# One ring of three PSUM banks for everything that ScalarE copies out

### What does this kernel compute?

```python
def _pna_forward(x, adj, W_pre, b_pre, W_post, b_post):
    n = adj.shape[1]
    h_i = jnp.broadcast_to(x[:, :, None, :], (x.shape[0], n, n, x.shape[-1]))
    h_j = jnp.broadcast_to(x[:, None, :, :], (x.shape[0], n, n, x.shape[-1]))
    h_mod = jnp.einsum('bnme,ed->bnmd', jnp.concatenate([h_i, h_j], -1), W_pre) + b_pre
    deg = adj.sum(-1)
    deg_safe = jnp.maximum(deg, 1.0)[..., None]
    mask = (adj > 0)[..., None]
    mean = jnp.einsum('bnm,bnmd->bnd', adj, h_mod) / deg_safe
    s2 = jnp.einsum('bnm,bnmd->bnd', adj, h_mod * h_mod)
    std = jnp.sqrt(jax.nn.relu(s2 / deg_safe - mean * mean) + EPS)
    mx = jnp.max(jnp.where(mask, h_mod, -NEG_BIG), axis=2)
    mn = jnp.min(jnp.where(mask, h_mod, NEG_BIG), axis=2)
    m = jnp.concatenate([mean, mx, mn, std], axis=-1)
    log_deg = jnp.log(deg + 1.0)[..., None]
    amp = m * (log_deg / AVG_D_LOG)
    att = m * (AVG_D_LOG / jnp.maximum(log_deg, EPS))
    m_cat = jnp.concatenate([x, m, amp, att], axis=-1)
    return jnp.einsum('bne,ed->bnd', m_cat, W_post) + b_post
# the layer's output: _layernorm(x + _pna_forward(x, ...))
```

### What does the change do?

All banks that ScalarE reads, except `ps_main`, become one ring of three banks, `ps_ring`. They are handed out in the order in which ScalarE copies them; `USES[kind][i]` is the place of use i of a kind in that order. One semaphore, `s_copied`, counts the copies and replaces seven. A bank is taken when the use three places before it has been copied. The q rows, which VectorE reads, get a bank of their own, `ps_q`. ScalarE's order follows TensorE's: the adj copy moves behind the hot copy in slot 0, the copy of the neighbour sums behind the hot copy in slot 1, and the z copy ahead of the table copy in slot 4; on TensorE the second half of z moves ahead of the table transposes in slot 4.

```diff
+ADJ_SLOT, SUM_SLOT, X_SLOT, Z_SLOTS, PQ_SLOT, Q_SLOT = 0, 1, 2, (3, 4), 5, 6
+RING = 3
...
+def scratch_uses():
+    order = []
+    for s in range(B + 4):
+        at = batches(s)
+        for f in range(FILLS):
+            if "M" in at and f == 0:
+                order.append(("msT", at["M"]))
+            if "Q" in at and f in T_SLOTS:
+                order.append(("tabT", TFILLS * at["Q"] + T_SLOTS.index(f)))
+            if "Q" in at:
+                order.append(("hot", FILLS * at["Q"] + f))
+            if "P" in at and f == ADJ_SLOT:
+                order.append(("adjT", at["P"]))
+            if "Q" in at and f == SUM_SLOT:
+                order.append(("uv", at["Q"]))
+            if "P" in at and f == X_SLOT:
+                order.append(("xT", at["P"]))
+            if "Z" in at and f == Z_SLOTS[0]:
+                order.append(("z", at["Z"]))
+            if "P" in at and f == PQ_SLOT:
+                order.append(("pq", at["P"]))
...
-        ps_hot = [ctx.enter_context(nc.psum_tensor(f"ps_hot{i}", [P, 2, N], F32)) for i in range(2)]
-        ps_a = ctx.enter_context(nc.psum_tensor("ps_a", [P, 4 * P], F32))
-        ps_b = ctx.enter_context(nc.psum_tensor("ps_b", [P, 4 * P], F32))
+        ps_ring = [ctx.enter_context(nc.psum_tensor(f"ps_ring{i}", [P, 4 * P], F32)) for i in range(RING)]
+        ps_q = ctx.enter_context(nc.psum_tensor("ps_q", [P, 4 * P], F32))
...
+        def copied(kind, count):
+            return 0 if count <= 0 else USES[kind][min(count, len(USES[kind])) - 1] + 1
+        def bank(kind, i):
+            return ps_ring[USES[kind][i] % RING]
...
+            def take_bank(kind, i):
+                wait(pe, s_copied, USES[kind][i] - RING + 1)
...
             def adj_transposes(b, c):
                 wait(pe, s_adj[c % 2], half(b, c))
-                wait(pe, s_pq, b)
-                wait(pe, s_tabT, TFILLS * (b - 1))
+                take_bank("adjT", b)
...
             def q_rows(b, c):
-                wait(pe, s_xT, b + 1)
-                wait(pe, s_uv, b)
-                wait(pe, s_z, b - 2)
+                wait(pe, s_copied, copied("xT", b + 1))
+                wait(pe, s_tab, TAB * b)
...
             def hot_rows(b, c, f):
-                wait(pe, s_hot, FILLS * b + f - 1)
+                take_bank("hot", FILLS * b + f)
...
             def table_transposes(b, c, f):
                 wait(pe, s_lower, H * b + (1 if 4 * (f + 1) <= RH else H))
-                if "P" in has:
-                    if f == 0:
-                        wait(pe, s_xT, b + 2)
-                    elif f == 1:
-                        wait(pe, s_pq, b + 2)
-                wait(pe, s_tabT, TFILLS * b + f - (1 if at(b, 0) else 0))
+                take_bank("tabT", TFILLS * b + f)
...
             def neighbour_sums(b, c):
-                wait(pe, s_adjT, b + 1)
-                wait(pe, s_pq, b + 1)
-                wait(pe, s_tab, TAB * (b + 1))
-                wait(pe, s_msT, b)
+                wait(pe, s_copied, copied("adjT", b + 1))
+                wait(pe, s_copied, copied("pq", b + 1))
+                take_bank("uv", b)
...
                     if "P" in has and f == Q_SLOT:
                         q_rows(p, c)
+                    if "Z" in has and f == Z_SLOTS[1]:
+                        z_nodes(n, c - 3, 1)
                     if "Q" in has and f in T_SLOTS:
-                        table_transposes(q, c - 1, T_SLOTS.index(f), has)
+                        table_transposes(q, c - 1, T_SLOTS.index(f))
...
                         msT_copy(m, c - 2)
-                    if "P" in has and f == 0:
+                    if "Z" in has and f == Z_SLOTS[1]:
+                        z_copy(n, c - 3)
+                    if "Q" in has and f in T_SLOTS:
+                        tableT_copy(q, c - 1, T_SLOTS.index(f))
+                    if "Q" in has:
+                        hot_copy(q, c - 1, f)
+                    if "P" in has and f == ADJ_SLOT:
                         adjT_copy(p, c)
-                    if "Q" in has and f == 1:
+                    if "Q" in has and f == SUM_SLOT:
...
                         uv_copy(q, c - 1)
-                    if "Q" in has and f in T_SLOTS:
-                        tableT_copy(q, c - 1, T_SLOTS.index(f))
-                    if "Q" in has:
-                        hot_copy(q, c - 1, f)
-                    if "P" in has and f == 2:
+                    if "P" in has and f == X_SLOT:
                         xT_copy(p, c)
-                    if "Z" in has and f == 4:
-                        z_copy(n, c - 3)
```

More of the change, by code:

```diff
@@ L69, with batches @@
 assert 2 ** TREE == N
+def batches(s):
+    return {n: s - i for i, n in enumerate("PQMZY") if 0 <= s - i < B}
+def scratch_uses():
[19 more added lines that the diff above has]
+                order.append(("pq", at["P"]))
+    uses = {}
+    for k, (kind, i) in enumerate(order):
+        uses.setdefault(kind, []).append(k)
+        assert len(uses[kind]) == i + 1
+    return uses
+USES = scratch_uses()
 def constants():
@@ L181, in pna_layer @@
         s_round = sem("round_in_psum")
-        s_adjT = sem("adjT_ready")
-        s_xT = sem("xT_ready")
+        s_copied = sem("scratch_banks_copied")
         s_p = sem("p_ready")
[L186 to L189, removed]
         s_std = sem("std_ready")
-        s_msT = sem("msT_ready")
         s_acc0 = sem("acc_started")
-        s_z = sem("z_copied")
         s_sq = sem("sumsq_ready")
@@ L224, in at @@
             return isinstance(s, int) and s == n
-        def table_ps(b, f):
-            return ps_main[0][:, 0].rearrange("p a n -> p (a n)") if at(b, 0) and f % 2 else ps_a
+        def copied(kind, count):
+            return 0 if count <= 0 else USES[kind][min(count, len(USES[kind])) - 1] + 1
+        def bank(kind, i):
+            return ps_ring[USES[kind][i] % RING]
         def steps(eng, one_step):
             for s in range(B + 4):
-                one_step(s, s % 4, "".join(n for i, n in enumerate("PQMZY") if 0 <= s - i < B))
+                one_step(s, s % 4, batches(s))
         x_rows = x.rearrange("b (p t) d -> b p t d", t=H)
@@ L319, in adj_transposes @@
                 wait(pe, s_adj[c % 2], half(b, c))
-                wait(pe, s_pq, b)
-                wait(pe, s_tabT, TFILLS * (b - 1))
+                take_bank("adjT", b)
                 for k in range(H):
                     for t in range(H):
-                        last = pe.transpose(ps_a[:, (k * H + t) * P:(k * H + t + 1) * P],
+                        last = pe.transpose(bank("adjT", b)[:, (k * H + t) * P:(k * H + t + 1) * P],
                                             adj_in[c % 2][:, t, k::H], ident[:])
@@ L329, in x_transposes @@
                 wait(pe, s_x[c % 2], half(b, c))
-                wait(pe, s_adjT, b + 1)
+                take_bank("xT", b)
                 pe.sem_inc(s_go_x, 1)
                 for t in range(H):
-                    last = pe.transpose(ps_a[0:D, t * P:(t + 1) * P], x_in[c % 2][:, t, :], ident[:])
+                    last = pe.transpose(bank("xT", b)[0:D, t * P:(t + 1) * P], x_in[c % 2][:, t, :], ident[:])
                 last.then_inc(s_xT_ps, 1)
             def q_rows(b, c):
-                wait(pe, s_xT, b + 1)
@@ L338, in q_rows @@
-                wait(pe, s_uv, b)
-                wait(pe, s_z, b - 2)
-                pe.matmul(ps_b[:, 0:H * PAD], w_qq[:], xT[c % 4][0:D].rearrange("d t m -> d (t m)"),
+                wait(pe, s_copied, copied("xT", b + 1))
+                wait(pe, s_tab, TAB * b)
+                pe.matmul(ps_q[:, 0:H * PAD], w_qq[:], xT[c % 4][0:D].rearrange("d t m -> d (t m)"),
                           start=True, stop=True).then_inc(s_q_ps, 1)
             def pq_nodes(b, c):
-                wait(pe, s_xT, b + 1)
@@ L345, in pq_nodes @@
-                wait(pe, s_tabT, TFILLS * (b - 1) + 1)
+                wait(pe, s_copied, copied("xT", b + 1))
+                take_bank("pq", b)
                 for t in range(H):
-                    last = pe.matmul(ps_a[:, t * P:(t + 1) * P], xT[c % 4][:, t, 0:P], w_pq[:], start=True, stop=True)
+                    last = pe.matmul(bank("pq", b)[:, t * P:(t + 1) * P], xT[c % 4][:, t, 0:P], w_pq[:], start=True, stop=True)
                 last.then_inc(s_pq_ps, 1)
             def hot_rows(b, c, f):
-                wait(pe, s_hot, FILLS * b + f - 1)
+                take_bank("hot", FILLS * b + f)
@@ L352, in hot_rows, with table_transposes @@
+                to = bank("hot", FILLS * b + f)
                 for r in range(2 * f, 2 * f + 2):
-                    last = pe.matmul(ps_hot[(c + f) % 2][:, r % 2, :], sign[:, r % RH, :], mask[c % 2][:, r // RH, :],
+                    last = pe.matmul(to[:, r % 2 * N:(r % 2 + 1) * N], sign[:, r % RH, :], mask[c % 2][:, r // RH, :],
                                      start=True, stop=True)
                 last.then_inc(s_hot_ps, 1)
-            def table_transposes(b, c, f, has):
```

(96 more changed lines are left out.)

### What did one profiled run look like?

The page is one execution under the profiler, slowest core; times in us unless marked ns, Lnnn a source line. Parts: engine busy times, 40 slices in busy tenths (PEclk is TensorE's granted clock), DMA queues, the critical chain, the costliest instruction groups (busy, mean ns, idle before and its releaser), DMA issues.

```text
span 654.8 us, 13469 instructions
## 1 busy us (share of the span) xinstructions
PE 579.2 (88%) x4419; PEld 413.3 (63%) x4419; DVE 597.7 (91%) x713; ACT 518.5 (79%) x1130; POOL 457.0 (70%) x625
## 2 busy tenths in 40 slices
PE   4788999988999999999999999999999999999874
PEld 2556666665666666666666666666666666666653
DVE  2789999998999999999999999999999999999984
ACT  3668888888888888888888888888888888888831
POOL 3848989977567876766678767666786676668711
PEclk9679899998999999999999999999999999999975
DMA  7542002000000000000000000000000000000000
GB/s 228 187 150 73 29 5 89 26 26 25 22 10 21 26 25 26 25 26 21 6 26 26 26 26 25 25 21 6 25 27 26 26 25 25 6 2 6 5 5 13
DMA packets 20119, 23.12 MB, mean 35 GB/s; under 512 B 3412, under 2 KB 11732, under 8 KB 20052
## 3 DMA queue, kind: packets, MB, share of 16 engines
q1 hardware_dynamic: 20052, 22.26, 11.1%
HBM read 20.15 MB, written 2.10 MB: 34 GB/s over the span
## 4 chain that ended last, share of the span: by engine, by line
PE 51%; DVE 38%; issue 8%; ACT 2%; SPq 1%; DMA 0%; POOL 0%; DVEq 0%; POOLq 0%
DVE acc L629 33%; PE ps_main L400 16%; PE ps_hot L353 9%; PE ps_a L367 5%; PE ps_b L379 4%; PE ps_b L425 3%; PE ps_b L421 3%; PE ps_b L422 3%; PE ps_a L347 2%; PE ps_b L340 2%; DVE table L619 2%; PE ps_a L324 2%; PE ps_b L410 1%; DVE deg L652 1%; PE ps_a L333 1%
## 5 line engine op out<-in xcount | busy, mean ns | idle before, releaser
L629 DVE TENSOR_TENSOR acc<-ps_main,acc 128x1024 f32<-128x1024 f32 x384 | 468.4, 1220 | 30.8 <-PE ps_main L400 16.6
L496 ACT ACTIVATE hot<-ps_hot,hot_bias 128x512 fp32r<-128x512 f32 x416 | 282.1, 688 | 8.6 <-PE ps_hot L353 8.6
L400 PE MATMUL ps_main<-hot,tableT 64*128 64x256 f32 x1664 | 213.2, 336 | 29.0 <-DVE acc L629 23.5
L400 PEld LDWEIGHTS ps_main<-hot,tableT 64*128 64x128 f32 x1664 | 126.9, 189 | 115.2 <-issue 57.9
L502 ACT ACTIVATE tableT<-ps_a 128x512 fp32r<-128x512 f32 (+1 forms) x221 | 125.1, 566 | 57.4 <-PE ps_a L367 50.2
L353 PE MATMUL ps_hot<-mask,sign 128*128 128x256 bf16 x832 | 166.9, 283 | 1.4 <-ACT sign L559 0.7
L787 POOL TENSOR_TENSOR parts<-table,parts 128x832 fp32r<-128x832 f32 x64 | 134.5, 2101 | 5.2
L367 PE MATMUL ps_a<-ident_r,parts 128*128 128x128 f32 x820 | 109.2, 254 | 25.0 <-ACT tableT L502 11.5
L367 PEld LDWEIGHTS ps_a<-ident_r,parts 128*128 128x128 f32 x820 | 82.8, 141 | 67.4 <-issue 62.0
L805 POOL TENSOR_TENSOR result<-y_out,rstd 128x128 f32<-128x128 f32 x32 | 12.8, 399 | 124.8 <-DVE rstd L646 124.8
L619 DVE TENSOR_TENSOR table<-table,ps_b 128x52 f32<-128x52 f32 (+2 forms) x192 | 82.9, 433 | 15.8 <-PE ps_b L340 15.5
(11 more groups left out here) (89 smaller groups left out, 638.8 us busy)
## 6 DMA issues: line engine op xcount, KB each, us to landing
adj_in<-in_adj_dram SPq DMA_DIRECT2D x32, 256.0 KB, 2.7
adj_all<-in_adj_dram SPq DMA_DIRECT2D x8, 1024.0 KB, 5.4
x_in<-in_x_dram SPq DMA_DIRECT2D x32, 64.0 KB, 1.8
out_dram<-result SPq DMA_DIRECT2D x32, 64.0 KB, 1.5
sign_f<-in_sign_dram SPq DMA_DIRECT2D x1, 832.0 KB, 4.4
w_ms<-in_L_gnn_W_post_dram SPq DMA_DIRECT2D x2, 48.0 KB
w_mx<-in_L_gnn_W_post_dram SPq DMA_DIRECT2D x2, 48.0 KB
w_fold<-in_L_gnn_W_post_dram SPq DMA_DIRECT2D x2, 48.0 KB
```

What stands on the lines that cost most here:

```text
L400: last = pe.matmul(ps_main[(c + f) % 2][:, j, r % 2, :], tableT[c % 2][rows, r, :], hot[c % 2][rows, r, :], start=True, stop=True)
L496: nc.scalar.activation(hot[c % 2][:, 2 * f:2 * f + 2, :], ps_hot[(c + f) % 2][:], ACT.Relu, bias=hot_bias[:, 0:1]).then_inc(s_hot, 1)
L629: nc.vector.tensor_tensor(a, ps_main[(c + r) % 2][:], a, ALU.max).then_inc(s_acc, 1)
```

### How long did it take before?

| | |
|---|---|
| time before, median of 3 runs | 657.51 us (656.62 to 659.41) |
| time of the profiled execution | 656.63 us |
| its span | 654.8 us |
| TensorE (PE) busy | 579.2 us, 88% |
| VectorE (DVE) busy | 597.7 us, 91% |
| ScalarE (ACT) busy | 518.5 us, 79% |
| GpSimd (POOL) busy | 457.0 us, 70% |
| VectorE round, `acc` from `ps_main` (L629) | 384 of 1220 ns; idle before them 30.8 us, 16.6 of it until the look-up matmul L400 |
| ScalarE copy of hot rows (L496) | 416 of 688 ns |
| ScalarE copy of table transposes (L502) | 221, mean 566 ns |
| TensorE table transposes (L367) | idle before them 25.0 us, 11.5 of it until the copy L502 |

### What happened to the run time?

The edit cost 4.4% of the run time.

| | before | after |
|---|---|---|
| time, median (4 runs each, same chip) | 657.60 us (656.62 to 659.41) | 685.78 us (684.12 to 692.61) |
| ratio, 95% interval | | 1.0445 (1.037 to 1.052) |
| span of the profiled execution | 654.8 us | 684.8 us |
| mean granted clock of TensorE | 0.962 | 0.919 |
| PE, DVE, ACT busy | 579.2, 597.7, 518.5 us | 615.6, 594.7, 518.4 us |

The account below looks back on a forecast made before the run. Each 18.8 us batch was taken as bound by TensorE, then VectorE. Over about 30 batches, 7.5 us plus perhaps 1 to 2 of new waits, with 1 to 2 perhaps back at the start, gave 665 us, range 659 to 670.

Parts of the forecast that it names:

- The removed table waits: Table transposes' waits for the previous copy, 11.5 us in all, lie where VectorE carries the chain; removing them gains nothing.
- The neighbour sums: Their first weights wait for slot 0's hot copy inside TensorE's stretch: some 0.25 us per batch, 7.5 us over about 30.
- The pq matmuls: In slot 5 they may wait up to 0.1 us more for the first table bank's copy; perhaps 1 to 2 us.
- The start: The start of the kernel may give 1 to 2 us back.
- The strongest other way: Removed table waits do hold up rounds; without all 11.5 us, 646 us. Chance of faster by over 0.5%: 0.06.

### Why was the prediction wrong?

The prediction was 665 us, in a range of 659 to 670; the kernel took 685.78 us. The direction was right, and so was the wait that it named, but that wait makes only a third of the loss; a second cost, larger than the first, was missing.

**The main cause.** More than half of the loss, 16 of 28 us, is TensorE's clock. In the changed kernel it falls to 1.2 GHz for 3.4 us (twice for 6.8) 21 times between 60 and 640 us (2 times before), each time starting within 1.1 us of the look-up that opens TensorE's own 11.5 us of the chain, and such a step lasts 20.2 us instead of 19.24. In the changed kernel each table transpose no longer waits for the copy of the one before; TensorE runs ahead, and its idle time gathers right ahead of that look-up. With only this wait put back, the falls went back to 2 and the time to 669.87 us. With the wait left away and six redundant matmuls a step put where TensorE idled, the falls went to 1 and the time to 664.39 us.

**The removed table waits stand where VectorE carries the chain of waits, so nothing was expected from them: this is the step that failed.** It held for the order of work: a step with a full clock lasts 19.25 us with these waits and 19.24 us without them. But the waits, 11.5 us in all for their copies and 25.0 us of idle time, were also what spread TensorE's idle time. TensorE had 6.71 us of work in the 8 us ahead of that look-up before and 6.85 us after; without the waits it does it early, and the last 2 us hold 0.98 us of work instead of 1.40. The prediction put the loss of these waits at nothing and did not ask what the clock makes of it; that loss cost 15.9 us, the difference of 685.78 and 669.87 us.

The Trainium skill, in "TensorE: Matmul & The Clock Gate", under "HAM oscillation — how this bites in real kernels", describes a kernel whose TensorE waits once a tile for a DMA, is throttled in the wait and starts the next tile at half clock; the section behind it in the Trainium skill, "A second HAM failure mode: psum-queue depth-cycling", tells of short pauses between groups of matmuls, with PSUM banks in rotation, that do the same. The traces here agree, and lie nearer to the second case: the pauses before the look-ups at 356.88 and 358.50 us are 0.23 and 0.80 us, and PEclk is 0.52 in the 2 us behind them, where all four windows ahead stand at 1.00. The first of these sections of the Trainium skill sees the cure in a loop that keeps TensorE at work, and the run with redundant matmuls agrees, with 664.39 against 685.78 us.

**The neighbour sums were to wait 0.25 us a step for the hot copy of slot 0, 7.5 us in all: right, and a little low.** The prediction's own two times, 328.12 and 327.84, are 0.28 us apart, which over 30 steps gives 8.4 us. The trace after has 0.30 us of idle time there. The kernel before with only this wait added took 665.68 us against 656.68 us, ratio 1.0143 (1.0117 to 1.017), and its step grew from 18.77 to 19.05 us.

**The pq matmuls were to wait up to 0.1 us a step for the copy of the first table bank, perhaps 1 to 2 us in all: place and size a step were right, the sum was low, and z was missing.** The 0.1 us alone is 3 us over 30 steps. What the ring adds beside the sums' wait and the clock is the difference between the ring with the table wait back, 669.87 us, and the kernel before with the sums' wait alone, 665.68 us: 4.2 us, with 0.20 us more in each step (19.05 to 19.25). On the chain the pq matmuls take 0.10 us more and the first half of z 0.07 us more; the wait for z's bank, free only after the hot copy of slot 2, was not foreseen.

**The start was to give 1 to 2 us back: not shown.** The first fold starts at 57.15 us, where it started at 58.20. But it starts at 57.06 us also in the kernel before with only the sums' wait added, which has no ring, so the 1.05 us need not come from the ring.

In sum: 9.0 us for the sums' wait, 4.2 us for the other waits of the ring and 15.9 us for the clock (685.78 less 669.87) make 29 us, against 28.2 us measured. The parts were measured beside different runs of the kernel before, so the last microsecond of the sum means nothing.

**The strongest other way, 646 us if the table waits held up rounds,** did not come: with these waits gone and the clock kept up by the redundant matmuls the kernel is still 1.0097 times (1.0064 to 1.0129) the time of before.

What stays open: why the clock falls in about two steps of three in the changed kernel and in every step when the neighbour sums are moved ahead of the hot rows (702.25 us, 28 falls), although the last 2 us hold 0.98 us of work in both. The traces show only that falls in a row start 20.5 us apart in both kernels. The first kernel's steps with a fall last 20.2 to 20.3 us, so that the falls drift through the step until some are missed; the second's last 20.47 us, so that they stay where they are. No run varied the length of the step alone.

### What carries over to other kernels?

Idle time of TensorE off the path is not free to move: ask where it will gather, and what stands behind it. If an edit takes waits away ahead of a stretch that TensorE bounds, look at the busy time in windows of 2 us ahead of that stretch, and at the granted clock in windows as short, since in slices of 17 us the row of the clock looked almost as before, with 21 falls in it. And where one ring emptied in order replaces a bank for each kind of data, list for each use which copy it now waits for; a wait that is moved within such a ring comes back at the next use (0.19 us saved at the sums, 0.11 us lost at z).

### What was unexpected in the hardware?

- The clock fell without a long pause. Ahead of the fall at 358.6 us TensorE had worked four microseconds without a stop, then 1.88 us of 2 and then 0.97 us of 2, with no pause over 0.80 us; the granted clock of the next 2 us was 0.52.
- A fall of 3.4 us at the wrong place costs 1.0 us of step time (19.24 to 20.2 us), as it lies on the part of the chain that TensorE carries. With the neighbour sums moved ahead of the hot rows it costs 1.3 us (20.47 us, against 19.17 us in the same order with the table wait back).
- More matmuls made the kernel faster: 192 more (4611 against 4419 in the profiled execution) and 21 us less.
